# A two-layer kernel on one core: accumulates ahead of the third scan behind a table switch, a new plan of the step, and the gate of images 0 to 6 inside the last step

### What does this kernel compute?

```python
# layer 0: group norm, then a selective state-space block over the 1024 pixels of an image
t  = layernorm(gn(x) as tokens) * ln_w + ln_b
xm, z = split(t @ in_proj_w.T)                 # 768 channels each
xc = silu(causal_conv3(xm))
dt, Bm, Cm = split(xc @ x_proj_w.T)            # 24, 16, 16
dt = softplus(dt @ dt_proj_w.T + dt_proj_b)
h_t = exp(dt_t * A) * h_{t-1} + dt_t * xc_t * Bm_t      # 768 channels x 16 states, along the pixels
y   = (sum over the 16 states of h_t * Cm_t + xc * D) * silu(z)
x1  = x + mlp(y @ out_proj_w.T)                # 384 -> 1536, gelu -> 384
# layer 1: group norm, a gate over 4 experts, the two best of them
scores = softmax(gn(x1) @ gate_w + gate_b)     # per pixel
out = x1 + sum over experts of coef_e * (relu(gn(x1) @ w1_e + b1_e) @ w2_e + b2_e)
```

### What does the change do?

- On VectorE, in a slot that follows a burst on ScalarE (`bursts`), accumulates 2 and 3 go ahead of the third scan, and up to three parts of other work may go there too (`BURST_QUOTA`).
- `ORDER` and `LAGS` are new; some parts move by a few slots.
- The spread accumulates are those of the states 1, 6, 9, 11 and 13 (`SPREAD_MASK`): 10 slots of 32, not 14. The buffer `ys` becomes three.
- In step 16 the gate of images 0 to 6 is worked in between O, M1 and M2 of the last unit. GpSimd's queue loads the small constants, then the 14 halves of x1, then the expert weights. The gate block of layer 1 is left with image 7.
- At the start ScalarE loads the table of exp and ln first, and its queue issues `w_in` and what follows only when both halves of x have landed.

```diff
-ORDER = ("Y3 Y4 Y5 DT3 pad:5:2:2 DT4 GN0 pad:5:20:10 pad:3:0:0 O0 DT5 O1 O2 MU0 pad:1:0:0 M1.0 "
-         "pad:1:7:5 M1.1 M1.2 M1.3 VAR0 M1.4 M1.5 pad:0:8:1 XM0 XM1 XM2 pad:2:0:1 M2.0 pad:3:2:2 "
-         "pad:0:8:0 XM3 M2.1 XM4 XM5 M2.2 Z0 Z1 Z2 M1.6 M1.7 pad:0:4:0 M1.8 XP0 M1.9 M1.10 M1.11 "
-         "pad:3:9:1 Y0 Y1 pad:3:3:1 DT0 pad:0:6:2 M2.3 DT1 pad:0:8:0 M2.4 Y2 DT2 M2.5 Z3 Z4 CT0 "
-         "Z5")
+ORDER = ("Y3 Y4 Y5 pad:3:0:3 DT3 pad:5:0:10 DT4 GN0 pad:5:19:6 O0 O1 DT5 O2 MU0 M1.0 pad:1:0:0 "
+         "M1.1 pad:1:7:3 M1.2 M1.3 VAR0 M1.4 M1.5 pad:0:8:4 XM0 XM1 pad:2:2:3 XM2 pad:3:2:1 M2.0 "
+         "XM3 M2.1 pad:0:11:1 XM4 XM5 M2.2 Z0 XP0 Z1 Z2 M1.6 M1.7 M1.8 M1.9 M1.10 M1.11 "
+         "pad:3:13:1 Y0 Y1 pad:3:3:0 M2.3 DT0 M2.4 DT1 pad:0:4:0 DT2 Y2 pad:0:8:0 M2.5 Z3 Z4 Z5 "
+         "CT0")
 LAGS = {"Y.dve": 1, "Y.pool": 1, "Z.act": 0, "O.act": 0, "M1.act": 0, "M2.dve": 1, "MU.dve": 1,
...
-        "XP.act": 4, "XP.sync": 0, "CT.dve": 7, "DT.act": 1, "DT.pool": 6, "GN.act": 3,
...
+        "XP.act": 7, "XP.sync": 1, "CT.dve": 8, "DT.act": 1, "DT.pool": 5, "GN.act": 3,
...
+BURST_QUOTA = 3
+SPREAD_MASK = 10818
 def spread(k, c):
-    return c == CH - 1 and k % 2 == 1 and k % NS < NS - 1
+    return c == CH - 1 and SPREAD_MASK >> k % NS & 1 == 1
...
             @block.scalar
             def _(eng):
+                eng.preload_act_table_set("natural_log_exp_and_others")
                 eng.dma_start(group, a["group"]).then_inc(s_group, 16)
+                eng.wait_ge(s_xs[HALVES - 1], 16)
                 eng.dma_start(w_raw, a["w_in"]).then_inc(s_in, 16)
...
+        def macs_after(i, burst):
+            if burst:
+                return ((0,), (1, 2, 3), ())[i]
+            return ((0,), (1,), (2, 3))[i]
...
+        def gate_load(eng):
+            e_zp.wait(eng, Unit(NB - 1, 1))
+            e_op.wait(eng, Unit(NB - 1, 0))
+            e_st.wait(eng, Unit(EARLY - 1, 1))
+            for n in range(EARLY * HALVES):
+                if n >= 4:
+                    eng.wait_ge(s_egm, n - 3)
+                eng.dma_start(places[n % 4], x_half(x1_d, Unit(n // HALVES, n % HALVES)))\
+                   .then_inc(s_gx[n % 4], 16)
...
+            def mean_pe(eng):
+                eng.wait_ge(s_small1, 16 * len(consts.loads))
+                gate.stats(images, gbank, pe=eng, dv=gate_marks(), pc=(s_gpe, 0), only="mean")
+                yield
...
+            def logits_stage(n):
+                def pe(eng):
+                    if n:
+                        eng.wait_ge(s_egc, n)
...
+                        eng.transpose(gtp[1 - h], gate.glt[:, 1 - h, :], ident[:, :])\
+                           .then_inc(s_egt, 1)
+                    if n < EARLY * HALVES:
+                        eng.wait_ge(s_gx[i], 16 * (n // 4 + 1))
...
+                        gate.logits_pe(eng, glp[h], j % 2, places[i]).then_inc(s_egm, 1)
...
+        def with_gate(entries):
+            after = {("O", 0): "mean", ("O", 1): "var", ("M1", 0): "off"}
+            logits = iter(range(EARLY * HALVES + 1))
+            for e in entries:
+                yield e
...
+                if e[1:3] in after:
+                    yield ("post", "G", after[e[1:3]], None)
+                elif e[1] in ("M1", "M2"):
+                    n = next(logits, None)
+                    if n is not None:
+                        yield ("post", "G", n, None)
...
+                    if e.rstrip("02") == "act":
+                        act_slot = max(slot + lag, act_slot)
+                        if sname in ("Z", "M1") or e == "act2":
+                            bursts.add(act_slot + 1)
...
                             scan_dve(eng, scan, k, i)
-                            if k >= 1:
-                                mac_dve(eng, scan, k - 1, i)
-                            if i == G3 - 1 and k >= 1 and not spread(k - 1, G3):
-                                mac_dve(eng, scan, k - 1, G3)
-                            dense_dve(DVE_QUOTA)
+                            for c in macs_after(i, k in bursts):
+                                if k >= 1 and not spread(k - 1, c):
+                                    mac_dve(eng, scan, k - 1, c)
+                            dense_dve(BURST_QUOTA if k in bursts and i == 1 else DVE_QUOTA)
...
                 for tile, src in consts.loads:
+                    eng.dma_start(tile, src).then_inc(s_small1, 16)
+                gate_load(eng)
+                for tile, src in consts.weights:
                     eng.dma_start(tile, src).then_inc(s_const, 16)
...
             @block.vector
             def _(eng):
-                dv.add(eng.memset(gs, 0.0))
-                for k in range(KC):
-                    for b in range(NB):
-                        dv.add(eng.bn_aggr(mv[:, k, b, :], st1[:, b, :, k, :]), "gn1 mv")
...
+                gate.aggregate(eng, dv, EARLY)
+                gate.stats(last, psum[0], dve=eng, dv=dv, ac=(s_act, 0), pc=(s_pe, 0))
+                gate.scale(eng, dv, last)
...
```

More of the change, by code:

```diff
@@ L229, in group_stats @@
         for src, dst, mark in ((mv[:, :, :, 0], mean_ps, "mean"), (tmp, var_ps, "var")):
+            if only not in (None, mark):
+                continue
             pe.wait_ge(*dv[tag + (" mv" if mark == "mean" else " sq")])
@@ L533, in spread_act @@
             g, n = scan_of(k)
-            if n == 1:
+            before = len([a for a in ADDS if a < (k, c)])
+            if n == FIRST:
                 e_cc.wait(eng, u)
                 e_yt.wait(eng, u, G3 * g + G3 - 1, back=1)
-            if len([a for a in ADDS if a < (k, c)]):
-                e_ad.wait(eng, u, len([a for a in ADDS if a < (k, c)]) - 1)
+            elif before >= NYS:
+                e_ad.wait(eng, u, before - NYS)
+            else:
+                e_ad.wait(eng, u, len(ADDS) + before - NYS, back=1)
             e_ht.wait(eng, u, CH * k + c)
-            e_sc.inc_by(eng.activation(yq[:, g, :] if n == 1 else ys[:, :],
+            e_sc.inc_by(eng.activation(yq[:, g, :] if n == FIRST else ys[:, before % NYS, :],
                                        ht[c % NHT][:, 0:G3 * P], ACT.Copy,
@@ L1092, in rest_marks @@
             return {k: (rv.sem, v) for k, v in rv.at.items()}
+        gv = Chain(sem("gate_dve"))
+        s_gact, s_gpe = sem("gate_act"), sem("gate_pe")
+        s_small1, s_gx = sem("gate_consts"), [sem(f"gate_x1_{i}") for i in range(4)]
+        s_egs, s_egm, s_egc, s_egt, s_elg = (
+            sem("early_weights"), sem("early_mm"), sem("early_copied"), sem("early_T"),
+            sem("early_logits"))
+        images = slice(0, EARLY)
+        places = [xn[:, 0, :, :], xn[:, 1, :, :], xc[:, 0, 0:KC, :], xc[:, 0, KC:2 * KC, :]]
@@ L1119, in step @@
             pe_parts, done, latest = [], 0.0, 0
-            for entry in plan:
+            bursts, act_slot = set(), 0
+            for entry in entries:
                 if entry[0] == "pad":
@@ L1334, in layer1 @@
         twt = sb("twt", [P, P])
-        s_x = [sem(f"gate_x{i}") for i in range(4)]
+        s_x = [sem(f"gate_x{h}") for h in range(HALVES)]
         s_pe, s_act, s_tw, s_split = sem("b3_pe"), sem("b3_act"), sem("b3_tw"), sem("b3_split")
-        ahead = 4
         s_gsb, s_gm, s_gc, s_gt, s_lg = (
@@ L1345, in layer1 @@
         pairs = [(i, j) for i in range(E) for j in range(i + 1, E)]
-        places = [xb[:, 0, :, :], xb[:, 1, :, :], *behind]
-        offp = psum[2][:, 0:NB * E].rearrange("p (b e) -> p b e", b=NB)
+        last = slice(EARLY, NB)
         glp, gtp = psum[4:6], psum[6:8]
@@ L1387, in _ @@
-                eng.wait_ge(s_lg, NU + ahead)
+                for h in range(HALVES):
+                    eng.wait_ge(s_gt, h + 1)
+                    gate.logits_dve(eng, EARLY * HALVES + h, gtp[h][:, 0:P]).then_inc(s_lg, 1)
+                eng.wait_ge(s_lg, HALVES)
                 dv.add(eng.tensor_reduce(mx[:, :], lg[:, :, :], AX.X, ALU.max))
@@ L1484, in _ @@
                                        ACT.Copy).then_inc(s_split, 1)
-                group_stats(None, eng, None, marks, (s_act, 0), (s_pe, 0), mv, consts.group,
-                            psum[0], tmp, gn1, eps, "gn1")
-                with eng.Fori(0, NB) as b:
-                    for h in range(HALVES):
-                        n1 = b * HALVES + (h + 1)
-                        eng.wait_ge(s_gt, n1 + (ahead - 2))
-                        eng.wait_ge(s_gm, n1 + ahead)
-                        eng.activation(glt[:, h, :], glp[h][:, 0:P], ACT.Copy).then_inc(s_gc, 1)
+                gate.stats(last, psum[0], act=eng, ac=(s_act, 0), pc=(s_pe, 0))
+                for h in range(HALVES):
+                    eng.wait_ge(s_gm, h + 1)
+                    eng.activation(gate.glt[:, h, :], glp[h][:, 0:P], ACT.Copy).then_inc(s_gc, 1)
                 eng.wait_ge(*marks["shifted"])
```

253 lines of the change are left out of this document (164 added, 89 removed), and 10 rows, old and new, of the table LAGS.

### What does the profiler show before the change?

How to read it: one execution, slowest core, us unless ns; L and a number is a source line. 1 busy time by engine, 2 the same in 40 slices (tenths; PEclk the granted TensorE clock), 3 DMA queues, 4 the chain that set the end, 5 groups by cost and what they waited for, 6 DMA issues and landing times. The chain is left out here.

```text
span 4339.7 us, 48846 instructions
## 1 busy us (share of the span) xinstructions
PE 3891.2 (90%) x15533; PEld 2308.3 (53%) x15533; DVE 3454.2 (80%) x4551; ACT 2623.6 (60%) x4166; POOL 2636.8 (61%) x1364
## 2 busy tenths in 40 slices
PE   5779898989898989899898989899988869999999
PEld 3444444454444444454444454445444348888887
DVE  4888989898988889899989898989899245555554
ACT  4667676767676767767676767676755324343333
POOL 2778787787878787878787878778786100000000
PEclk8679999999999999999999999999989969999999
DMA  4121222122222122221212222222222331111110
GB/s 170 40 69 61 88 64 86 63 82 78 77 72 83 61 86 74 78 95 57 92 61 88 67 82 68 81 74 77 72 78 84 119 112 39 39 58 39 39 39 34
DMA packets 150434, 317.86 MB, mean 73 GB/s; under 512 B 15388, under 2 KB 15772, under 8 KB 149700
## 3 DMA queue, kind: packets, MB, share of 16 engines
q1 hardware_dynamic: 145536, 292.75, 20.7%
q0 software_dynamic: 3920, 17.98, 1.1%
q10 hardware_dynamic: 756, 4.44, 0.3%
HBM read 289.36 MB, written 25.76 MB: 73 GB/s over the span
## 5 line engine op out<-in xcount | busy, mean ns | idle before, releaser
L485 POOL TENSOR_TENSOR vv<-big,bb 128x1536 f32<-128x1536 f32 x512 | 1767.3, 3453 | 663.0 <-DVE hh L525 593.3
L496 ACT ACTIVATE bank<-big,a_neg 128x512 f32<-128x512 f32 x1536 | 1046.6, 689 | 807.6 <-DVE hh L525 801.5
L581 PEld LDWEIGHTS bank<-ident,hh 128*128 128x128 f32 x6144 | 761.2, 148 | 1192.0 <-DVE yy L567 720.8
L581 PE MATMUL bank<-ident,hh 128*128 128x128 f32 x6144 | 1051.9, 294 | 312.2 <-DVE yy L567 250.1
L567 DVE SCALAR_TENSOR_TENSOR yy<-bank,ct,yy 128x384 f32<-128x384 f32 x1696 | 997.2, 599 | 90.0 <-PE bank L581 87.9
L525 DVE TENSOR_TENSOR_SCAN hh<-bank,hl,vv 128x512 f32<-128x512 f32 x768 | 977.4, 1274 | 108.0 <-ACT bank L496 106.0
L525 DVE TENSOR_TENSOR_SCAN hh<-bank,vv 128x512 f32<-128x512 f32 x768 | 931.5, 1215 | 118.7 <-ACT bank L496 105.7
L701 PE MATMUL bank<-tt,wring 128*128 128x512 f32 x1152 | 555.5, 596 | 2.9 <-ACT hid L716 1.1
L732 PE MATMUL bank<-hid,wring 128*128 128x512 f32 x1152 | 552.5, 593 | 2.7 <-ACT hid L716 2.7
L1685 POOL DMA_DIRECT2D out<-xb x16 | 12.2, 765 | 841.2 <-DVE xb L1680 841.2
L1635 ACT ACTIVATE big<-bank,vv 128x512 f32<-128x512 f32 x192 | 132.2, 688 | 386.8 <-PE bank L1556 386.4
(11 more groups left out here) (168 smaller groups left out, 5106.5 us busy)
## 6 DMA issues: line engine op xcount, KB each, us to landing
bb<-b_rows SPq DMA_DIRECT2D x512, 256.0 KB, 3.4
wring<-in_w_m SPq DMA_DIRECT2D x192, 384.0 KB, 3.1
xb<-x_scratch SPq DMA_DIRECT2D x24, 768.0 KB, 4.6
xn<-in_x SPq DMA_DIRECT2D x16, 768.0 KB, 4.7
xr<-in_x SPq DMA_DIRECT2D x16, 768.0 KB, 6.1
x_scratch<-xr SPq DMA_DIRECT2D x16, 768.0 KB, 5.0
out<-xb POOLq DMA_DIRECT2D x16, 768.0 KB, 3.9
big<-in_x SPq DMA_DIRECT2D x14, 768.0 KB, 5.7
```

The costliest lines, as they stand in the source:

```text
L485: e_v.inc_by(eng.tensor_tensor(vv[:, k % 2, :, :], wu[:, G3 * g:G3 * g + G3, :], bb[:, k % NBB:k % NBB + 1, :].to_broadcast([P, G3, T]), A ...
L496: e_da.inc_by(eng.activation(da[t % NDA][:, :], dt[:, j, :], ACT.Exp, scale=a_neg[:, j, n:n + 1]))
L581: ins = eng.transpose(ht[c % NHT][:, i * P:(i + 1) * P], hh[:, k % 2, i, c * P:(c + 1) * P], ident[:, :])
```

### How fast was the old version?

| what | us |
|---|---|
| median of 3 runs (lowest, highest) | 4341.02 (4339.59, 4341.23) |
| the profiled execution, its time | 4341.33 |
| the profiled execution, first to last instruction (span) | 4339.7 |
| start and step -1, up to the first scan | 0 to 110.9 |
| step 0, first scan to the next step's first scan | 196.5 |
| steps 1 to 14, each | 204.5 to 205.4 |
| step 15, first to last scan | 191.5 |
| step 16, to the last statistics of x1 | 3365.8 to 3456.2 |
| gate of layer 1, first aggregate to last logit | 3460.1 to 3523.2 |
| choice of experts, up to the first product | 3523.2 to 3545.7 |
| expert products and output | 3545.7 to 4334.7 |

### What was predicted before the run?

The prediction took VectorE and TensorE, each above 88% busy and waiting for each other in sixteen scanning steps, as the bound. From 4341.3 us it took 60 (steps), 10 (start) and 7 (gate): 4264, range 4205 to 4325.

### Faster or slower?

Change in run time: -2.9%.

The changed kernel takes **4215.3 us** (median of four runs, 4215.2 to 4216.4) beside 4340.7 (4339.6 to 4341.2) for the kernel before on the same chip: 125.4 us less, a ratio of 0.9712 with a 95% interval from 0.9695 to 0.9729. The forecast was 4264, 77 us less. The result is inside the range, and outside the likeliest case's own range (4240 to 4290): the direction was right and the size too small. The profiled span is 4214.7 us.

The account below looks back on a forecast made before the run.

Parts of the forecast that it names:

- likeliest case: The forecast's main case for the whole kernel: 4264 us, chance 0.52, own range 4240 to 4290.
- Part 1: Burst slots: accumulates ahead of the third scan fill VectorE's wait for dA, 6.6 us a step; TensorE takes back 1.5.
- the price of accumulate 3: Burst slots: accumulate 3 fills 0.53 us of VectorE's wait, its transposes of group 3 taken as ready.
- Part 2: Spread slots, ten for fourteen: four more accumulates cost VectorE 2.1 us a step, fewer ScalarE copies win 1.0.
- the copy's price: ScalarE ahead of bursts: without a spread copy a burst comes 0.35 us sooner; three such give 1.0 us a step.
- The moved parts: Parts moved in the steps' order keep their instructions and stay ahead of their readers: 0, within 1 us a step.
- Steps 0 and 15 together: First and last scanning steps, with three and five bursts: 4 us less together.
- Part 3: Start: x lands 8.3 us sooner and two table loads go, 2.6 us; 10 us less taken, bounds 0 and -13.
- Part 4: Gate of layer 1: fourteen halves leave, -34.3 us, and step 16 gains 27.5; net -7, bounds +15 and -14.
- VectorE gains more: Rival in the steps: ScalarE's lighter queue shortens remaining waits, 6.5 us a step won, 4224 us; chance 0.13.
- TensorE takes over: Rival in the steps: VectorE's gain becomes waits for transposes, 1 us a step kept, 4308 us; chance 0.2.
- the slower rival: Rival in burst slots: accumulate 3 waits for group 3's transposes and holds the third scan, 4377 us; chance 0.06.

Follow-up runs that it names:

- e10: Changed kernel with only accumulate 2 ahead of the third scan behind a burst, accumulate 3 behind it: 4229.1 us.
- e3: Changed kernel with spread accumulates in the fourteen odd slots, as before, not in the ten of the mask: 4264.3 us.
- e13: Changed kernel with the pad of three back ahead of O0 and DT4's part on ScalarE one slot later: 4241.2 us.
- e4: Kernel before with only the order behind a burst: accumulates 2 and 3 ahead of the third scan, three dense parts there: 4288.7 us.
- e1: Changed kernel with accumulates 2 and 3 behind the third scan in every slot and one dense part a scan, as before: 4282.2 us.
- e6: Changed kernel without ScalarE's first load of the table with exp and ln: 4221.4 us.
- e2: Changed kernel with the order, pads and lags of the kernel before, the burst slots following from them: 4263.0 us.
- e12: Changed kernel with CT0 between Z3 and Z4 in the order, which puts it on DT2's PSUM bank: 4236.5 us.

### Why the size was wrong

- **Part 1, the fill.** Right in kind; in slots 9, 15 and 19 also in size (0.92 to 0.98 us won against 1.06). Slots 21, 11 and 25 gave 0.85, 0.71 and 0.09, and the whole 4.0 us net where 6.6 - 1.5 = 5.1 were put down: 1.1 too much. The step that failed is the price of accumulate 3: 0.53 us of fill like accumulate 2, since "their data need not be late". e10 shows 0.5 us a step for all six; the transposes of group 3 are late once VectorE asks sooner (in slot 9 behind four dense matmuls).
- **Part 2, the spread slots.** Forecast +1.1 us a step; with the new plan measured -3.1 (e3). Accumulates back on VectorE do cost what was said (six slots, 4, 6, 8, 20, 22 and 24, get one back and are 0.4 to 0.6 us longer than in e3; slots 7 and 23 give one up), but the odd slots behind them win up to 2 us. The step that failed is the copy's price, 0.35 us each: it counted the copy's place in ScalarE's queue and not its wait for group 3, 1.67 us in slot 20 of e3, with the burst behind it, which comes 1.12 us later for it. The trace of the kernel before had such waits in plain sight, over two steps (waiter <- releaser: total us, times, longest us):

```profile
ACT ys L540 <- PE bank L581: 16.3, 22, 1.3
```

Of the 3.1 us, 1.3 are slot 7's, where a copy less ahead of it and an accumulate less in it meet; these were not tried apart.
- **The moved parts, put down at 0.** The pad that moves from O0 to DT3 is worth 1.6 us a full step through TensorE's clock (e13), and the rest of the new plan loses 1.5 us unless the new spread slots come with it. Plan and spread slots together bring 3.3 us a full step in the presence of the order (e4 to the changed kernel), 2.7 in its absence (before to e1), where the forecast had +1.1. This is the main error of the steps: -2.7 - 4.0 = -6.7 against +1.1 - 5.1 = -4.0. Steps 0 and 15 together changed by +0.1, not -4.
- **Part 3, the start.** The loads of x gave 7.6 us (forecast 8.3), the two table loads 2.8 (2.6). By the Trainium skill's ScalarE: Activation LUTs, "What ACT_TABLE_LOAD costs", they would have been 5.3, which e6's trace does not show. Missing was the plan's share, 8.2 us (e2), 6.9 of it CT0's bank of PSUM (e12): "CT0's transposes behind Z5" stood among the moved parts at 0. 7.6 + 2.8 + 8.2 = 18.6 of the 18.9.
- **Part 4, the gate.** Net -12.2 against -7. In step 16 the logits of a half cost about what was said (records of 0.86 and 0.27 us, where 0.86 and 0.33 were put down). The 2.0 us for logit copies that M1 does not cover did not come, and the wait for the small constants is 2.97 us, not 4.0:

```profile
3269.94 2.34 PE L321 MATMUL bank<-vv 128*128 128x7 f32 x18 [2.97 <-DMA vv<-in_b2e]
```

The statistics of one image alone are no quicker, as forecast (4.00 us on TensorE, small VectorE operations up to 2.55):

```profile
3375.33 1.83 DVE L328 TENSOR_TENSOR vv<-vv 128x3 f32<-128x3 f32 x1
3377.20 2.55 DVE L330 TENSOR_TENSOR vv<-vv 128x3 f32<-128x3 f32 x1
...
3382.38 4.00 PE L321 MATMUL bank<-vv 128*128 128x1 f32 x18 [7.28 <-DVE vv L332]
```

No run took the gate apart; its sizes are read from the two traces.
- **The rivals.** "VectorE gains more" had the size (6.5 us a step, 4224) and half the reason: ScalarE's lighter queue did shorten the waits, through the copies, but only with the new plan, and the pad was not in it. "TensorE takes over" happened in single slots (9, 19, 21), not in the step. Accumulate 3 does hold the third scan, as the slower rival said, by up to 1.56 us (slot 11). Without it in front e10 wins 0.2 to 0.3 us each in slots 11 and 12, 15 and 16, and 25 and 26, but loses 0.3 to 0.5 each in 9, 19 and 21, where the scan waits for dA in that time, and is slower in sum. (The chances of the cases that the range takes in sum to 0.90, not 0.86.)

### What carries over to other kernels?

A copy or an addition that is moved off a busy engine must be priced with the wait in front of it and with what stands behind it in the new engine's queue, not by its own duration. A change of order is not free because its instructions are the same: look where its pads leave TensorE idle, which matmuls come next, and which buffer each moved stage gets. And parts that were made for each other (here bursts' places and spread slots) must be priced together: each alone was worth a tenth of the two.

### What did the runs show of the hardware?

- The granted clock makes the place of an idle stretch matter: the same pad, three units long, makes a step 1.6 us longer ahead of O0 (granted 0.50 in slot 2, 0.68 in slot 3) than ahead of DT3 (0.70, then 1.00).
- A small VectorE instruction can last as long as GpSimd's: L335 of the start (L247 in the kernel before) took 0.18 us before and takes 3.46 in the changed kernel, from 88.65 to 92.11, beside two GpSimd products that run from 85.25 for 6.82 us, to 92.07:

```profile
85.25 6.82 POOL L575 TENSOR_TENSOR vv<-big,bb 128x1536 f32<-128x1536 f32 x2
```

It ends with the second of them. The sooner start did not lose 3 us by this, for the kernel before had the same wait one step further up the chain: there the first square of the statistics, L242, lasts 3.33 us beside the same two products, and both end at about 105.4:

```profile
98.57 6.79 POOL L485 TENSOR_TENSOR vv<-big,bb 128x1536 f32<-128x1536 f32 x2
...
102.07 3.33 DVE L242 TENSOR_TENSOR xr<-xr 128x21 f32<-128x21 f32 x1
```

The Trainium skill's SBUF — State Buffer, "SBUF: two separate sides", says that a VectorE operation with two SBUF inputs and a GpSimd operation that reads SBUF share a pair of ports, and that the later one waits until the first has ended; the two ends, 92.07 and 92.11, agree.
